# Column pieces on ScalarE's queue, more filler matmuls in the first shells, and u ahead of g in the last chunk of a batch

**Profile.** The page is one execution under the profiler, slowest core; times in us unless marked ns, Lnnn a source line. Parts: engine busy times, 40 slices in busy tenths (PEclk is TensorE's granted clock), DMA queues, the critical chain, the costliest instruction groups (busy, mean ns, idle before and its releaser), DMA issues.

```text
span 405.1 us, 6921 instructions
## 1 busy us (share of the span) xinstructions
PE 393.9 (97%) x2556; PEld 209.7 (52%) x2556; DVE 165.6 (41%) x569; ACT 135.6 (33%) x328; POOL 109.6 (27%) x122
## 2 busy tenths in 40 slices
PE   6789999999999999999999999999999999999996
PEld 6666676545444444444444444444444444444455
DVE  2989998732058004620165004800364005700002
ACT  1897898587104120311104110401113110411021
POOL 1022255536034110451045102431045104401111
PEclk9989999999999999999999999999999999999999
DMA  8999999901500140012201040014001130010001
GB/s 247 338 338 343 333 261 227 159 3 53 157 0 26 53 129 2 26 54 73 58 8 44 26 129 0 26 52 128 2 26 53 31 99 2 30 50 26 28 26 53
DMA packets 66937, 37.64 MB, mean 93 GB/s; under 512 B 16480, under 2 KB 65120, under 8 KB 66912
## 3 DMA queue, kind: packets, MB, share of 16 engines
q1 hardware_dynamic: 66912, 37.30, 34.0%
HBM read 25.23 MB, written 8.39 MB: 83 GB/s over the span
## 4 chain that ended last, share of the span: by engine, by line
PE 68%; DVE 17%; POOL 5%; ACT 4%; issue 3%; DMA 1%; SPq 0%; POOLq 0%; DVEq 0%; ACTq 0%
PE acc L1319 18%; PE acc L1321 18%; PE acc L1320 18%; DVE stage L929 7%; DVE stats L917 5%; POOL rstd L542 4%; PE tp L1289 3%; PE acc L1431 3%; PE tp L1302 2%; DVE mv L922 2%; PE tp L1326 2%; DMA x<-in_x_dram 1%; ACT stage L1091 1%; PE tp L1327 1%; PE tp L1328 1%
## 5 line engine op out<-in xcount | busy, mean ns | idle before, releaser
L1319 PE MATMUL acc<-mat,g 128*128 128x512 f16 x496 | 188.5, 380 | 0.2 <-DVE g L672 0.2
L1320 PE MATMUL acc<-mat,g 128*128 128x512 f16 x496 | 188.5, 380 | 0.0
L1321 PE MATMUL acc<-mat,g 128*128 128x512 f16 x496 | 188.4, 380 | 0.0
L715 DVE SCALAR_TENSOR_TENSOR stage<-stage,acc 128x512 f16<-128x512 f16 x31 | 21.2, 685 | 181.7 <-ACT stage L1091 181.5
L1321 PEld LDWEIGHTS acc<-mat,g 128*128 128x128 f16 x496 | 48.6, 98 | 58.8 <-issue 0.6
L1319 PEld LDWEIGHTS acc<-mat,g 128*128 128x128 f16 x496 | 48.6, 98 | 52.1 <-issue 0.7
L1320 PEld LDWEIGHTS acc<-mat,g 128*128 128x128 f16 x496 | 48.6, 98 | 51.4 <-issue 0.3
L1224 ACT ACTIVATE stage<-tp,y_out 128x128 f32<-128x128 f32 x124 | 35.4, 369 | 96.3 <-PE tp L1328 93.7
L1091 ACT ACTIVATE stage<-acc 128x512 f16<-128x512 f32 x31 | 18.6, 600 | 71.7 <-PE acc L1321 71.7
L1242 ACT ACTIVATE g<-stage 128x1024 f16<-128x1024 f32 x12 | 12.8, 1068 | 71.8 <-DVE stage L929 71.8
L534 POOL TENSOR_TENSOR stage<-stage 128x512 f32<-128x512 f32 x15 | 21.9, 1457 | 55.3 <-ACT stage L1224 55.3
(11 more groups left out here) (82 smaller groups left out, 357.3 us busy)
## 6 DMA issues: line engine op xcount, KB each, us to landing
out_dram<-stage SPq DMA_DIRECT2D x31, 256.0 KB, 2.3
stage<-in_x_dram SPq DMA_DIRECT2D x8, 512.0 KB, 5.1
mat<-in_adj_dram SPq DMA_DIRECT2D x13, 256.0 KB, 7.6
x<-in_x_dram SPq DMA_DIRECT2D x6, 512.0 KB, 4.8
mat<-in_adj_dram SPq DMA_DIRECT2D x11, 192.0 KB, 7.1
stage<-in_adj_dram SPq DMA_DIRECT2D x3, 512.0 KB, 5.9
stage<-in_adj_dram SPq DMA_DIRECT2D x1, 960.0 KB, 7.1
stage<-in_adj_dram SPq DMA_DIRECT2D x1, 896.0 KB, 9.1
```

The lines of the kernel that those rows point to most:

```text
L715: nc.vector.scalar_tensor_tensor(out=u16[:, j % 2, 1], in0=u16[:, j % 2, 0], scalar=U_DOWN, in1=acc[:, j, :], op0=ALU.mult, op1=ALU.subtra ...
L1319: nc.tensor.matmul(acc[:, j, :], g[:, par, m, 0, :], blocks(m, a, b, 0), start=(m == 0), stop=False)
L1320: nc.tensor.matmul(acc[:, j, :], g[:, par, m, 1, :], blocks(m, a, b, 0), start=False, stop=False)
L1321: return nc.tensor.matmul(acc[:, j, :], g[:, par, m, 2, :], blocks(m, a, b, 1), start=False, stop=(m == NB - 1))
```

**Old kernel.**

- time, median of 3: 405.45 us
- the profiled execution's own time: 407.06 us
- its span: 405.1 us
- TensorE (PE) busy: 393.9 us, 97%
- VectorE (DVE) busy: 165.6 us, 41%
- ScalarE (ACT) busy: 135.6 us, 33%
- GpSimd (POOL) busy: 109.6 us, 27%
- data moved: 37.64 MB, mean 93 GB/s

**Reference program.**

```python
h = jnp.maximum(_layernorm(x, axis=-1), 0.0)        # x: (8, 2048, 128)
HW = jnp.einsum('bnf,fo->bno', h, W)                # W: (128, 128)
A_norm = jax.nn.relu((A + A.T) * 0.5)               # A: (2048, 2048)
D = jnp.sum(A_norm, axis=1)
d_inv_sqrt = jnp.where(D > 0, jnp.where(D > 0, D, 1.0) ** (-0.5), 0.0)
DAD = d_inv_sqrt[:, None] * A_norm * d_inv_sqrt[None, :]
L_norm = jnp.eye(N) - DAD
out = x + jax.nn.relu(jnp.einsum('nm,bmo->bno', L_norm, HW))
```

**Modification.** The columns of shells 0 and 1 (nine transfers) are issued by ScalarE at the start of its program, on its own queue; SyncE leaves them out. In `PE_ORDER` two W groups grow from 12 to 20 and from 20 to 32, and four V groups (8, 8, 7 and 2 matmuls) are added in shells 1 to 3. A V writes into the bank of the T, C or M that follows it, and first waits until that bank is free. In the batches' last two chunks ScalarE makes both halves of `g_hi` after `u_hi` of the third chunk, and VectorE makes `u_lo` of the third chunk ahead of `g_lo`. Two products by W move in TensorE's order: those of batch 0's chunks three and four by one step later, and those of each batch's last chunk by two steps earlier.

```diff
-            "W40 T0.0 T0.1 W12 T0.2 T0.3 T0.4 W20 T1.0 W6 T1.1 W6 P0.0 T1.2 P0.1 T1.3 P0.2 C0 M0.0 M0.1 "
-            "T2.0 M1.0 T2.1 P0.3 T2.2 T2.3 C1 M1.1 T3.0 M2.0 T3.1 P1.0 P1.1 T3.2 T3.3 P1.2 C2 P1.3 M2.1 "
+            "W40 T0.0 T0.1 W20 T0.2 T0.3 T0.4 W32 T1.0 W6 T1.1 W6 P0.0 T1.2 P0.1 T1.3 P0.2 C0 M0.0 M0.1 "
+            "V8 T2.0 M1.0 T2.1 P0.3 T2.2 T2.3 V8 C1 M1.1 V7 T3.0 V2 M2.0 T3.1 P1.0 P1.1 T3.2 T3.3 P1.2 "
...
+        def on_scalar_queue(k, j):
+
+            return k < 2
...
-                load_col(k, j, n, col_here[k][i])
+                if not on_scalar_queue(k, j):
+                    load_col(k, j, n, col_here[k][i])
...
+                u_lo(c + 2, 2)
                 g_lo(b + 1, 0, 1 - par)
-                u_lo(c + 2, 2)
                 g_lo(b + 1, 1, 1 - par)
                 u_lo(c + 3, 3)
...
         def _(act):
+            for k in range(2):
+                for i, (j, n) in enumerate(blocks_of(k)):
+                    if j == k:
+                        j, n = k + 1, n - 1
+                    if on_scalar_queue(k, j):
+                        nc.scalar.dma_start(col_part(k, j, n).rearrange("p (j c) -> p j c", c=P),
+                                            adj[j * P:(j + n) * P, k * P:(k + 1) * P].rearrange("(j p) c -> p j c", p=P)
+                                            ).then_inc(col_here[k][i], 16)
...
                 for j in range(NCH - 1 if last else NCH):
-                    if ln and j >= NCH - 2:
-                        g_hi(b + 1, j - (NCH - 2), 1 - par)
                     c = NCH * b + j
-
                     relu_out(c - 1, (j - 1) % NCH, 2 * b + (j - 1) // 2)
                     u_hi(c, j)
+                    if ln and j == NCH - 2:
+                        g_hi(b + 1, 0, 1 - par)
+                        g_hi(b + 1, 1, 1 - par)
...
-            def keep_warm(n):
+            def keep_warm(o, n):
 
 
                 for _ in range(n):
-                    nc.tensor.matmul(acc[:, 0, 0:P], ident16[:, :], ident16[:, :], start=True, stop=True)
+                    nc.tensor.matmul(o, ident16[:, :], ident16[:, :], start=True, stop=True)
...
+                elif kind == "V":
+                    use = next(u for u in steps[n:] if u[0] in "TCM")
+                    bank_free(pe, *use)
+                    keep_warm(tp[:, bank_of(*use), 0:P], k)
...
-            TAIL = (3, 6, 9, 13)
+            TAIL = (3, 6, 10, 14)
...
-                        if m == (HALF + 2 if j == 0 else HALF) and not (j == 0 and first):
+                        if m == HALF and not (j == 0 and first):
                             times_w(c - 1, (j - 1) % NCH)
```

More of the change, by code:

```diff
@@ L1359, in _ @@
             pe.wait_ge(consts_done, 2)
-            for kind, k, *i in steps:
+            for n, (kind, k, *i) in enumerate(steps):
                 if kind == "T":
@@ L1367, in _ @@
                 elif kind == "W":
-                    keep_warm(k)
+                    keep_warm(acc[:, 0, 0:P], k)
+                elif kind == "V":
+                    use = next(u for u in steps[n:] if u[0] in "TCM")
+                    bank_free(pe, *use)
+                    keep_warm(tp[:, bank_of(*use), 0:P], k)
                 else:
```

**Outcome.** New time over old: 1.0159, so slower.

The changed kernel takes 412.81 us (median of 4 runs, 411.91 to 412.94) against 405.51 us before in the same set: ratio 1.0159, 95% interval 1.013 to 1.0188. It is slower.

The account below looks back on a forecast made before the run. TensorE, with work for 393.9 of 405.1 us, was taken to set the end. Gains of 1.7 + 1.2 + 0.3 = 3.2 us less about 0.6 left 2.6, so 402.8 us, 8 in 10 between 401.0 and 405.0.

Parts of the forecast that it names:

- moving the columns to the second queue: At the start, TensorE waits 1.2, 1.5 and 0.9 us for the adjacency; issuing columns from ScalarE's queue gains 0.3 us.
- The rival that was named: Columns land later, ScalarE is held, 45 added fillers (2.4 us) miss waits: 406.5 us; slower by over 0.2% given 0.10.
- The fillers and the clock: From 25 to 30 us the mean granted clock is 0.66; 25 new fillers in earlier TensorE gaps recover 1.7 us.
- the 0.6 us set aside for VectorE: VectorE, busy 4.97 of 5 us between 50 and 55 us, can hand back about 0.6 us as new waits.
- The order of u and g: In the batches, six TensorE waits for the lo part of u, 1.2 us together, go when u precedes g.

**Why the prediction was wrong.**

The forecast was 402.8 us, as the sum of three gains less something handed back. The measured time is 412.81 us against 405.51 before (ratio 1.0159, interval 1.013 to 1.0188). The main cause is that the column pieces of shells 0 and 1 (the first two column blocks of the matrix) land late on ScalarE's queue: TensorE's wait for columns grew from 1.2 to 7.3 us, and the transposes of the third piece of shell 1 started at 25.02 instead of 16.02 us. With these columns put back on SyncE's queue, and all else of the change kept, the kernel took 403.36 us.

- **The step that failed: moving the columns to the second queue was counted as a gain of 0.3 us, because they would start earlier.** Only the five pieces of shell 0 were issued earlier; the four of shell 1 were issued later (at 7.2 to 12.19 instead of 5.89 to 8.41 us), since ScalarE was held in the issues ahead of them, and all but the first of the nine landed later. Of the third piece of shell 1, 3.8 us of the delay are the later issue, and 6.2 us that it took 14.3 instead of 8.1 us to land. The transfer engines were already full, as the prediction said, so the second queue brought no bandwidth and only another order. In the old order, on one queue, pieces stood ahead of the rows of later shells; on two queues, equal numbers of packets went to each (909 and 909 from 10 to 15 us), and those of the columns carry 0.5 KB against 1.4 KB on the mean, 7.6 KB while a row was moving (0.03 against 0.38 MB from 8 to 9 us). From 5 to 10 us the columns got 0.37 of 1.98 MB. When SyncE's later loads were made to wait for the columns, these moved 1.09 MB in that stretch, and the wait for columns shrank to 1.3 us. The Trainium skill, in "DMA: Bandwidth & Descriptors", section "Issuing engines are not separate DMA queues", says that transfers started by different engines run on the same 16 transfer engines and interleave, and that issuing from several saves only issue time. The traces agree on the shared engines: from 5 to 25 us the four stretches of 5 us moved 396, 348, 305 and 329 GB/s with two queues and 358, 331, 349 and 341 with one, on the mean about 345 in both. Issue time, though, was not saved here: ScalarE's nine issues took 13.56 us. The same page of the Trainium skill, under "Queues, rings and completion order", says that a transfer engine takes turns between the queues by packets; the 909 and 909 agree with it, and the 161 and 165 from 8 to 10 us, but not the 332 and 591 from 5 to 8 us.

- **The rival that was named came true, at the wrong price.** The prediction gave it 406.5 us: late columns, a held ScalarE and fillers outside waits. The first two happened; the third did not decide anything: in the changed kernel the 32 fillers ran straight into the next transposes, but after those TensorE still had to wait 2.25 us for the third piece, and with the columns back the fillers fit into waits. What was missing is that work at the start is a chain: the columns are needed to finish shell 0's sums and shell 1, and nothing later hides the delay, because TensorE waits only once from 38 us to the end (0.7 us, in the last chunk). Across the five kernels with the new fillers and order the final time followed the start of the first column sums to within 0.8 us.

- **Was it the held ScalarE?** It spent 13.56 us in nine issues and started its first relu at 15.61 instead of 9.56 us. Holding it alone, with the columns on SyncE and on time, and a first relu at 14.02 us, gave 409.55 us: 6.2 us of about 9.4. With the last two column pieces of shell 1 issued late by SyncE and ScalarE free the kernel took 414.85 us. In the changed kernel the hold also delayed the issue of shell 1's pieces; beyond that the two overlap, and the last thing before the transposes of the third piece is a wait of 2.25 us for that piece. The hold is thus a second cost, mostly hidden behind the first, and it comes from the same source: with SyncE's later loads made to wait the nine issues took 8.08 us, the third piece was transposed at 20.72 us, and the kernel took 407.17 us. How much freeing ScalarE alone would win in the changed kernel was not measured.

- **The fillers and the clock: a term read off one execution, and most likely not in the median.** The prediction took 1.7 us for the stretch from 25 to 30 us at a mean granted clock of 0.66. With the columns back on SyncE the clock there is 1.00, and against the profiled execution of before, batch 0's first u is read 1.0 us earlier (84.2 instead of 85.2 us). But that execution took 407.06 us, 1.6 above the median, at a mean granted clock of 0.996 over the whole span. Of 13 other executions of the kernel before, ten ran at 0.999 or 1.000 and took 405.26 to 406.16 us; only three ran at 0.996, and took 407.35 to 407.70 us. Since 1.7 us are 0.004 of the span, an estimate from these numbers is that the half clock from 25 to 30 us belongs to the three and to the profiled one, and that the forecast's start of 405.45 us never held it, so that little of the 1.7 us could be won. By the same estimate (a span of 403.9 us less the 319.9 us of the next point) the median execution of before reads that u near 84.0 us, so the start won nothing with the columns back; whether part of that is the 0.6 us set aside for VectorE stays open. Of the kernel before, no execution at 0.999 or 1.000 has a trace, and no run had the fillers alone, so this is not shown.

- **The order of u and g: right in kind, too small in size.** The prediction took the six waits at their 1.2 us. All are gone, in the change too. From the first read of batch 0's first u to the end the profiled execution of before took 319.9 us, and those of the change and of the four kernels made from it took 317.2 or 317.3 us: 2.7 us less. That is about the whole 2.5 us that the kernel with the columns back gained by the medians. A likely reading: each wait also breaks the overlap of matmuls. One of them, before:

```profile
127.24 0.38 PE L1320 MATMUL acc<-mat,g 128*128 128x512 f16 x1
127.45 0.38 PE L1321 MATMUL acc<-mat,g 128*128 128x512 f16 x1
128.05 0.23 PE L1326 MATMUL tp<-w,stage 128*128 128x128 f16 x1 [0.21 <-DVE stage L715]
```

The next matmul started 0.60 us after the last one, against 0.21 us inside the run, so the wait cost 0.39 us where its own length is 0.21 us. Six such cost 2.3 us; a seventh, of 0.3 us for ScalarE, makes most of the rest. No run had the new order alone.

**What to carry to other kernels.**

When the transfer engines are already full, a second queue changes only the order of arrival: ask which transfer now gets ahead of the one that is waited for, and compare packet sizes, since equal packet counts give the queue of small pieces the smaller share. An engine that issues transfers ahead of its own work is held as long as its queue is, so look up when its first real instruction must start. Undoing one part of a mixed change is worth a run at once: here the fillers and the new order gained about 2.5 us together and the moved columns lost about 9.4. And before a term is read off one profiled execution, compare its time and its mean granted clock with those of the others.

**What the runs showed of the hardware that was not expected.**

ScalarE could be held in its queue for 13.56 us by nine transfers of 1.90 MB in all; single issues took from 0.46 to 4.12 us. With SyncE's later loads made to wait, the same nine took 8.08 us. SyncE was held as well: four column issues from 4.09 us on took 8.22 us. The table load of 1.28 us stood behind the issues in ScalarE's program and so came right ahead of the first relu, at 14.32 us; before, it ran in the first 5 us, while ScalarE had nothing else to do.

A wait of 0.21 us on TensorE cost 0.39 us from start to start: a matmul of 512 columns is shown as lasting 0.38 us, while in a run the next one starts 0.21 us behind it (the profile models the ends of matmuls, so the split is its own).

The granted clock stood at 0.50 and 0.51, the lower of its two levels (1.2 GHz), from 10 to 20 us of the changed kernel, after a wait of TensorE of 4.30 us up to 11.08 us, and the 20 and 32 fillers took 2.34 and 3.32 us there instead of 1.28 and 1.95. Behind the 32 fillers the next transposes started without a wait; at the full clock, with the columns back, a wait of 0.9 us stood there.
